# Where the constant of a layer norm's variance is added: a product of its own, or the copy out of PSUM

### What is the reference?

```python
def _layer_norm(x, gamma, beta, eps=1e-05):
    mean = jnp.mean(x, axis=(-2, -1), keepdims=True)
    var = jnp.mean(jnp.square(x - mean), axis=(-2, -1), keepdims=True)
    return (x - mean) * jax.lax.rsqrt(var + eps) * gamma + beta

out = jax.nn.silu(scale * _layer_norm(x, gamma, beta) + shift)
out = out @ W_in + b_in
out = jax.nn.silu(scale * _layer_norm(out, gamma, beta) + shift)
out = out @ W_out + b_out
return out + x
```

### What does the change do?

The second product per layer norm (`to_var` times the column `eps`) goes; the copy of the variance from PSUM becomes an addition of the constant with the same input and output. The column `eps` and its fill on GpSimd go, and the fill of `to_var` now raises the semaphore by 2, so that its counts stay.

```diff
-    eps = sb("eps", [P, 1])
...
         pool.memset(to_nmean, -MEAN_OF).then_inc(consts_made, 1)
-        pool.memset(to_var, MEAN_OF).then_inc(consts_made, 1)
-        pool.memset(eps[:], LN_EPS / MEAN_OF / P).then_inc(consts_made, 1)
+        pool.memset(to_var, MEAN_OF).then_inc(consts_made, 2)
...
         def spread(n):
             dve.wait_ge(var_full, n + 1)
-            dve.tensor_copy(var[:, n:n + 1], stat_bank[:, J:J + 1]).then_inc(var_set, 1)
+            dve.tensor_scalar(var[:, n:n + 1], stat_bank[:, J:J + 1], LN_EPS, None, ALU.add).then_inc(var_set, 1)
...
         def variance(n):
             pe.wait_ge(squared, n + 1)
-            pe.matmul(stat_bank[:, J:J + 1], to_var, ssq[:, n:n + 1], start=True, stop=False)
-            pe.matmul(stat_bank[:, J:J + 1], to_var, eps[:], start=False, stop=True).then_inc(var_full, 1)
+            pe.matmul(stat_bank[:, J:J + 1], to_var, ssq[:, n:n + 1], start=True, stop=True).then_inc(var_full, 1)
```

### What did one profiled run look like?

How to read it: one execution, slowest core, us unless ns; L and a number is a source line. 1 busy time by engine, 2 the same in 40 slices (tenths; PEclk the granted TensorE clock), 3 DMA queues, 4 the chain that set the end, 5 groups by cost and what they waited for, 6 DMA issues and landing times.

```text
span 1628.8 us, 27195 instructions
## 1 busy us (share of the span) xinstructions
PE 1590.9 (98%) x9318; PEld 1310.7 (80%) x9318; DVE 1166.1 (72%) x2767; ACT 978.8 (60%) x2329; POOL 394.8 (24%) x606
## 2 busy tenths in 40 slices
PE   6799999999999999999999999999999999999999
PEld 4678777767777777777777688988999999999998
DVE  6799887897878787878777576785565656565643
ACT  5688764887777777777777845353333424243422
POOL 6688800313131313131311120101010010202010
PEclk9899998999999999999999999999999999999999
DMA  7112215644444444444345544866455555646451
GB/s 307 76 52 104 103 62 142 161 105 118 118 118 118 118 118 118 118 110 123 82 105 163 188 162 179 318 246 241 166 216 212 206 202 189 236 167 254 154 208 71
DMA packets 61825, 254.80 MB, mean 156 GB/s; under 512 B 10580, under 2 KB 15956, under 8 KB 45944
## 3 DMA queue, kind: packets, MB, share of 16 engines
q1 hardware_dynamic: 61688, 253.06, 47.7%
HBM read 153.93 MB, written 48.23 MB: 124 GB/s over the span
## 4 chain that ended last, share of the span: by engine, by line
PE 87%; DVE 4%; DMA 3%; ACT 2%; POOL 2%; issue 1%; SPq 1%; DVEq 0%; POOLq 0%; ACTq 0%
PE psum L83 23%; PE psum L84 23%; PE psum L85 22%; PE psum L1647 5%; PE psum L1667 5%; PE psum L1697 4%; DMA k_raw<-in_w_in 1%; PE psum L1588 1%; PE psum L1596 1%; PE psum L2581 1%; PE psum L1578 1%; DMA w_factors<-k_normed 1%; DMA k_stack<-w_factors 1%; PE psum L1683 0%; DMA k_stack<-k_maxima 0%
## 5 line engine op out<-in xcount | busy, mean ns | idle before, releaser
L1347 ACT ACTIVATE psum<-psum,b_mx 128x512 f32<-128x512 f32 (+3 forms) x512 | 258.8, 508 | 63.9 <-DVE b_mx L1094 62.3
L1094 DVE CUSTOM_DVE_ANT_0 psum<-psum,b_mask 128x512 f32<-128x512 f32 (+3 forms) x512 | 244.7, 506 | 53.0 <-PE psum L1647 47.5
L2528 ACT ACTIVATE k_act<-k_stack_f,k_smalls 128x512 f32<-128x512 f32 x112 | 80.9, 722 | 304.8 <-DVE k_stack_f L2367 298.5
L1359 ACT ACTIVATE k_exps<-psum 128x512 f32<-128x512 f32 (+1 forms) x384 | 195.0, 532 | 60.4 <-PE psum L1667 57.7
L968 POOL TENSOR_SCALAR_AFFINE_SELECT k_exps<-k_exps 128x256 f32<-128x256 f32 x256 | 95.1, 407 | 380.6 <-ACT k_exps L1359 380.4
L2346 DVE TENSOR_TENSOR k_act_lo<-k_act,k_act_hi 128x512 fp32r<-128x512 f32 x112 | 77.7, 694 | 121.7 <-ACT k_act_hi L2531 121.7
L2227 POOL TENSOR_SCALAR k_result<-k_result,k_pb 128x512 f32<-128x512 f32 x32 | 58.5, 1841 | 436.7 <-DVE k_result L2286 436.7
L83 PE MATMUL psum<-k_act_hi,k_w_hi 128*128 128x512 f32 x384 | 150.9, 393 | 0.2 <-DVE k_act_lo L2339 0.2
L84 PE MATMUL psum<-k_act_lo,k_w_hi 128*128 128x512 f32 x384 | 150.6, 392 | 0.0
L85 PE MATMUL psum<-k_act_hi,k_w_lo 128*128 128x512 f32 x384 | 150.2, 391 | 0.0
L2367 DVE TENSOR_TENSOR k_raw<-psum,k_raw 128x256 f32<-128x256 f32 x168 | 70.5, 421 | 104.8 <-PE psum L85 94.1
(11 more groups left out here) (377 smaller groups left out, 4421.0 us busy)
## 6 DMA issues: line engine op xcount, KB each, us to landing
k_stack<-w_factors SPq DMA_DIRECT2D x35, 1792.0 KB, 8.2
k_stack<-k_samples SPq DMA_DIRECT2D x384, 128.0 KB, 2.4
k_weights<-w_factors SPq DMA_DIRECT2D x17, 1792.0 KB, 7.8
x<-k_tokens SPq DMA_DIRECT2D x10, 1024.0 KB, 3.9
k_tokens<-x SPq DMA_DIRECT2D x8, 1024.0 KB, 5.4
d<-k_result SPq DMA_DIRECT2D x32, 256.0 KB, 2.9
k_raw<-x SPq DMA_DIRECT2D x8, 1024.0 KB, 4.8
k_raw<-d SPq DMA_DIRECT2D x8, 1024.0 KB, 6.9
```

Source lines behind the costliest of these rows:

```text
L1094: last = dve.tensor_tensor_reduce(got, got, mask[:, S - width:S], -INV_SQRT_DH, -2.0 * MASKED, ALU.add, ALU.min, mx[n % 2][:, h, t:t + 1])
L1347: act.activation(sc(n, u)[:, at:at + width], sc(n, u)[:, at:at + width], ACT.Exp, bias=mx[n % 2][:, h, t:t + 1], scale=-1.0, accum_out=sum ...
L1359: act.activation(exps[n % 2][:, h, at:at + width], by_key(n, u)[:, 0:width], ACT.Exp, scale=INV_SQRT_DH).then_inc(k_act, 1)
L2528: act.activation(act_f[:], whole_tile, ACT.Gelu, bias=small(smalls, "b1", 2 * pair % M + second)).then_inc(pair_gelu, 1)
```

### How fast was the old version?

| what | before |
|---|---|
| median of 3 runs | 1628.68 us |
| lowest, highest | 1628.41, 1629.93 us |
| profiled execution, its own time | 1630.64 us |
| its span in the profile | 1628.8 us |
| TensorE matmul busy | 1590.9 us (98%) |
| TensorE weight load busy | 1310.7 us (80%) |
| VectorE busy | 1166.1 us (72%) |
| ScalarE busy | 978.8 us (60%) |
| GpSimd busy | 394.8 us (24%) |
| mean granted TensorE clock | 0.992 |

### What did the forecast say?

TensorE was taken to set the pace in the first 240 us, where the change acts. Thirteen products gave 2.6 us and three early ones 0.1, so 1628.7 less 2.7 made 1626.0 us, range 1623.8 to 1629.2.

### What happened to the run time?

The edit hardly moved the run time (-0.22%).

| what | before | changed |
|---|---|---|
| median of 22 runs each | 1630.23 us | 1626.38 us |
| lowest, highest | 1627.99, 1632.64 us | 1623.51, 1632.77 us |
| profiled execution, its own time | 1630.64 us | 1625.93 us |
| its span | 1628.8 us | 1624.1 us |
| TensorE matmul busy | 1590.9 us | 1586.1 us |

The ratio of changed to before is 0.9978, with a 95% interval of 0.997 to 0.9985: 3.6 us faster, between 2.4 and 4.9 us. The time predicted was 1626.0 us with a range of 1623.8 to 1629.2.

A forecast was written before the change was run, and what follows sets the result against it.

The forecast's parts named there:

- The price of one product: On TensorE, one removed product was taken to cost 0.22 us, the distance between the second product's start and the large product's.
- thirteen of them, less a tenth in one stretch: Thirteen products between 71.6 and 230.4 us make 2.9 us; a tenth or so off from 60 to 120 us leaves 2.6.
- The deduction for waits: From 60 to 120 us TensorE idles a tenth of the time for inputs, so 2.9 us was cut to 2.6.
- The addition costs what the copy cost: On VectorE, the addition replacing the 0.15 us copy on a 128x1 column was expected to last the same, within 0.02 us.
- the bound of 0.2%: Whole kernel: forecast 0.17% less, within 0.2% though near it; chances 0.32 faster beyond it, 0.62 within, 0.06 slower beyond.
- The feared slower way: Earlier starts reorder VectorE and GpSimd work; one or two large-product waits of 2 us outweigh the gain, giving 1630 us.

### Why the prediction held, and which step of it did not

The cause of the measured gain (1630.23 to 1626.38 us, ratio 0.9978 with an interval of 0.997 to 0.9985) is the product removed from TensorE. With the product dropped and VectorE's copy left as it was, the kernel took 1626.28 us against 1630.82; with the addition made on VectorE and a product of zeros kept on TensorE, 1630.74 us. How the removal becomes 3.6 us is shown only in part: inside the modulation the traced execution is 1.3 us ahead at its end, and the rest arises later, at a stretch of lower clock near 280 us and at a wait for a transfer at 882 us, and neither is shown to come of the product.

The times in the modulation are read at the eleven instructions of VectorE that take a layer norm's variance out of PSUM between 96 us and the modulation's end; the seventh of them is at 167 us.

- **The price of one product**, 0.22 us from start to start, was right. The gap from the variance product to the large one fell from 0.36 to 0.14 us, and nine products in a row took 0.21 us each.
- **That thirteen of them, less a tenth in one stretch, would shorten the modulation by 2.6 us** was the step of the prediction that failed. Between the first and the last of the eleven variances ten products were removed and 0.7 us gained, 0.07 us each; the last variance came 1.3 us earlier. The sum took TensorE as the holder and gave each product its price. TensorE did hold the stretch from 97 to 167 us before, but GpSimd's orthogonalization, with its passes to VectorE, came so close behind that it held the stretch as soon as TensorE had less to do: six products were removed there and 0.2 us gained. Two tests showed it. With four more products per norm this stretch grew by 5.4 us for 24, the full 0.22 each. With GpSimd's squaring instruction left out of both kernels it took 70.3 us with the products, as before, and 68.9 without them: the removal gave 1.4 us, the whole price of six. From 167 us to the end of the modulation a product was worth 0.13 us, removed (four gave 0.5 us) or added (16 cost 2.0). TensorE has waits there, the longest for VectorE near 180 us, of 1.3 us in the kernel before and 1.9 us in the changed one; which of them took the rest of the price is not shown.
- **The deduction for waits was also mis-sized.** The tenth of idle time was meant for the stretch from 60 to 120 us, where five of the thirteen products stand; a tenth of their 1.1 us is 0.1 us, and 0.3 was taken off.
- **The 0.6 us by which the first of the eleven variances is earlier** can't be given to the product. Six of the sixteen removed products stand ahead of it, but at this point the traces of unlike kernels differ as much without it: the kernel with the product of zeros was 0.7 us later than the kernel before, and the one with the product alone dropped 1.3 us earlier.
- **The rest of the gain was not in the sum.** In the pair of traces the lead is 1.3 us at 231 us, 2.9 us at about 870 us, and 4.7 us at the end. Of the step from 1.3 to 2.9 us, 1.4 us lie between two instructions of VectorE at 274 and 301 us, which are 26.8 us apart before and 25.5 changed; both kernels run at the lower clock for a part of it (mean granted clock 0.66 before and 0.77 changed from 275 to 290 us). This can't be put down to the product: the two instructions are 25.3 us apart in the kernel with the product of zeros too, at an unchanged time in its runs, and 26.7 in the one with five products. The last step, 1.7 us, is TensorE's wait at 882 us for the transfer of the maxima behind two loads of 1 MB.
- **Is that wait a matter of the kernel?** It was in the traces of the kernel before (1.7 us), of the one with a product of zeros (1.8), of the one before with a shorter GpSimd chain (2.1) and of the changed kernel with nine products added late (1.8), and was missing or 0.2 us in the changed one, in the one with the product alone dropped, in the changed one with a shorter GpSimd chain and in the one with five products per norm. The kernel with nine late products was 2.5 us behind the changed one before the wait, and its median is 4.8 us above it, which fits a wait that comes in most of its executions. One trace per kernel can't say in how many it comes, and no place in time orders the eight. So it is shown that the wait accounts for 1.7 us of the traces' 4.7; that the change takes it away in most executions fits the medians (3.9 us, where the modulation gives 1.3) and is not shown. Against it stands that with the shorter GpSimd chain, where the removal gave 1.8 us between the variances and the wait is in one trace and not in the other, the medians are only 2.3 us apart.
- **The addition costs what the copy cost**: 152 ns against 151.
- **The time itself** came to 1626.38 us, 0.4 us from the 1626.0 forecast, and that is luck in good part. The kernel before ran at 1630.23 us in 22 runs where three had given 1628.68, so the sum started 1.5 us too low. The modulation gave 1.3 us where 2.7 were counted, 1.4 too many. What later stretches gave, about 2.5 us by the medians, was not counted and made up for most of both. The measured 0.22% lies just beyond the bound of 0.2%, on the side (faster by more than that) that was given a chance of 0.32, with an interval across it.
- **The feared slower way**, in which waits of 2 us for VectorE or GpSimd outweigh the gain, did not come; TensorE's wait near 180 us grew by 0.6 us, and the one wait of about 2 us ran the other way.

### What carries over to other kernels?

Time taken from the engine that holds a stretch is worth its full price only down to the next chain: look for the second chain in the rows, above all where it hands over between two engines on every step, before multiplying price by count. Busy shares don't measure how far behind it lies. Adding the same work several times is an easy test: where it costs in full (here 0.22 us each) while removing it gives next to nothing (0.03 us each), a second chain lies close behind. With differences of a few us in 1600, compare two traces at several fixed points before giving the whole to the edit, since part of it can arise half the kernel later at a wait that the edit never touches.

### What did the runs show of the hardware?

The same 64x1 power instruction of GpSimd, the first of each step of the orthogonalization, mostly takes 0.56 us or about 1.5 us. Here in the kernel before (start us, us, engine, line, operation):

```profile
98.97 1.50 POOL L234 TENSOR_TENSOR k_gs_root<-k_gs_row,k_gs_half 64x1 f32<-64x1 f32 x1 [0.79 <-DVE k_gs_row L308]
...
111.23 0.56 POOL L234 TENSOR_TENSOR k_gs_root<-k_gs_row,k_gs_half 64x1 f32<-64x1 f32 x1
```

and what VectorE does at these times:

```profile
98.82 1.23 DVE L357 SCALAR_TENSOR_TENSOR k_z<-k_z,k_inv,k_beta_t 128x1024 f32<-128x1024 f32 x1
...
111.09 0.70 DVE L370 SCALAR_TENSOR_TENSOR k_samples<-psum,k_smalls,k_samples 128x512 f32<-128x512 f32 x1
```

The slow one began 0.15 us after an instruction of VectorE with two large operands in SBUF and ended 0.4 us after it, while VectorE had begun another like it; the fast one ran beside an instruction with one of its large operands in PSUM. The other rows of this instruction in the kernel before show the same. Of its 32, 19 took 1.14 to 2.51 us, and each of them began while an instruction of VectorE with two operands in SBUF ran and ended 0.4 to 0.5 us after it. The other 13 took 0.54 to 0.62 us and none of them began so. The Trainium skill, page "GPSIMD Engine Reference", section "Specifications", says that the two engines share their way into SBUF and collide when VectorE reads two SBUF inputs; these rows agree. In the changed kernel this one instruction has 17.6% of the chain that held the stretch from 97 to 165 us, so the collisions are likely part of why GpSimd's chain was so near to TensorE's; no run took them away.

In the kernel with nine late products TensorE's clock fell behind them (stretch in us, its length, PE, PEld, DVE, ACT, POOL; then clock, DMA share, GB/s):

```profile
225.00:230.00 5.00, 5.00 (x37) 4.55 (x36) 3.16 (x4) 4.12 (x5) 0.00 (x0) 1.00 0.51 210
230.00:234.00 4.00, 4.00 (x18) 3.34 (x17) 2.91 (x6) 0.18 (x1) 0.55 (x1) 0.57 0.01 2
234.00:240.00 6.00, 6.00 (x29) 4.85 (x27) 4.61 (x8) 5.39 (x7) 1.29 (x2) 1.00 0.00 0
```

From 227.97 to 230.13 us the engine had run nothing but these products and the norm's own, of one column each, and it then ran for 4 us at a mean granted clock of 0.57, the lower level of 1.2 GHz for most of it. That cost 1.6 us beyond the products' own 1.9 us. The Trainium skill, page "TensorE: Matmul & The Clock Gate", section "What's actually happening", says that the clock is throttled by default and that activity releases the throttle. This run agrees in so far as the clock fell behind products of one column and rose again under large ones.
